# A ternary FFN / long convolution layer on eight cores: fused abs-sum, two transpose buffers, and an earlier activation load

**Trace summary.** One profiled execution on the slowest core, in us unless ns is written; L12 is line 12 of the kernel. 1 busy time (PEld: TensorE's weight loads), 2 busy tenths in 40 slices (PEclk: granted clock), 3 DMA queues, 4 the chain that ended last, 5 costly groups with the idle time before them and its releaser, 6 DMA issues. The chain is left out here.

```text
span 13080.7 us, 91388 instructions; the slowest of 8 cores (12943.9 to 13080.7 us)
## 1 busy us (share of the span) xinstructions
PE 6967.9 (53%) x29647; PEld 3079.2 (24%) x30210; DVE 4473.0 (34%) x8346; ACT 2262.4 (17%) x2093; POOL 439.5 (3%) x646
## 2 busy tenths in 40 slices
PE   0000566665766576633334444445766666666666
PEld 0000223222323232222221111112322223222223
DVE  3431333343334333445452121213323333333233
ACT  1110122222322232200000111111112111211121
POOL 0000000000000000012220000000000000000000
PEclk9999888887888888865556677777888888888888
DMA  2333444444444444432223223224344444444444
GB/s 84 104 104 92 132 141 137 135 133 128 127 145 134 137 130 135 133 90 70 88 69 100 65 60 87 63 59 140 123 132 135 136 128 132 135 134 130 132 132 113
DMA packets 1143405, 1499.00 MB, mean 115 GB/s; under 512 B 1026520, under 2 KB 1026521, under 8 KB 1091996
## 3 DMA queue, kind: packets, MB, share of 16 engines
q1 hardware_dynamic: 72236, 1009.10, 20.9%
q10 hardware_dynamic: 1006912, 250.01, 11.4%
q0 software_dynamic: 63792, 234.00, 6.1%
HBM read 1076.71 MB, written 166.46 MB: 95 GB/s over the span
## 5 line engine op out<-in xcount | busy, mean ns | idle before, releaser
L552 PE MATMUL pp<-f_wb,f_q1T 128*128 128x512 bf16 x8028 | 3202.4, 399 | 2550.6 <-DMA f_wb<-wuT 866.7
L553 PE MATMUL pp<-f_wb,f_q1T 128*128 128x512 bf16 x8027 | 3192.2, 398 | 48.6 <-DVE f_x L635 32.7
L631 PE MATMUL pp<-f_wb,f_qT 128*128 128x512 bf16 x8030 | 1827.4, 388 | 757.5 <-DVE f_pr L558 748.1
L558 DVE SCALAR_TENSOR_TENSOR f_pr<-pp,f_au,f_sl 128x1024 bf16<-128x1024 f32 x512 | 657.2, 1284 | 3560.0 <-ACT f_sl L556 3560.0
L552 PEld LDWEIGHTS pp<-f_wb,f_q1T 128*128 128x128 bf16 x8192 | 834.7, 102 | 3692.4 <-issue 2819.6
L631 PEld LDWEIGHTS pp<-f_wb,f_qT 128*128 128x128 bf16 x8192 | 814.5, 100 | 1770.2 <-issue 847.7
L556 ACT ACTIVATE f_sl<-pp,f_ag 128x1024 bf16<-128x1024 f32 x512 | 570.0, 1113 | 3299.9 <-PE pp L553 2510.6
L553 PEld LDWEIGHTS pp<-f_wb,f_q1T 128*128 128x128 bf16 x8192 | 832.0, 102 | 1046.7 <-issue 168.5
L583 ACT ACTIVATE f_sv<-f_pr,p_mag,f_s 128x1024 f32<-128x1024 bf16 x512 | 635.0, 1240 | 1185.1 <-DVE f_s L575 756.4
L899 PE MATMUL pp<-a_w,a_pT 128*128 128x512 bf16 x1004 | 374.2, 550 | 757.1 <-DMA a_pT<-a_gg 754.3
L584 DVE TENSOR_SCALAR f_pr<-f_sv 128x1024 bf16<-128x1024 f32 x512 | 355.3, 694 | 671.3 <-ACT f_sv L583 671.3
(11 more groups left out here) (169 smaller groups left out, 4425.5 us busy)
## 6 DMA issues: line engine op xcount, KB each, us to landing
f_wb<-wgT SPq DMA_DIRECT2D x128, 2048.0 KB, 11.8
f_wb<-wuT SPq DMA_DIRECT2D x128, 2048.0 KB, 17.9
f_wb<-wdT SPq DMA_DIRECT2D x64, 4096.0 KB, 12.5
c_tp<-kpad POOLq DMA_DIRECT2D x256, 256.0 KB, 3.9
f_x<-x SPq DMA_DIRECT2D x16, 2048.0 KB, 17.0
x1b<-f_x POOLq DMA_DIRECT2D x64, 512.0 KB, 4.6
a_x<-x1b SPq DMA_DIRECT2D x8, 4096.0 KB, 12.8
x2b<-a_x POOLq DMA_DIRECT2D x64, 512.0 KB, 2.9
```

The costliest lines, as they stand in the source:

```text
L552: mm1 = s.do("tensor", lambda e, l=lhs, rh=rhs_g, p=pg, h=half, j=j: e.matmul(p[:, h * 512:(h + 1) * 512], l, rh, start=(j == 0), stop=(j ...
L553: mmt = s.do("tensor", lambda e, l=lhs, rh=rhs_u, p=pu, h=half, j=j: e.matmul(p[:, h * 512:(h + 1) * 512], l, rh, start=(j == 0), stop=(j ...
L558: pv1 = s.do("vector", lambda e, p=pu, c0=c0, pc=pcol: e.scalar_tensor_tensor(out=s_pr[:, pc:pc + 1024], in0=p[:, :], scalar=st_au[:, c0:c ...
L631: last_mm = s.do("tensor", lambda e, q=r * 4 + ib, k=k, p=pd, h=half, i2=i2: e.matmul(p[:, h * 512:(h + 1) * 512], s_qTl[q][:, k * 128:(k ...
```

**Starting point.**

| what | value |
|---|---|
| time, median of 2 runs | 13071.85 us (13046.59 to 13097.11) |
| profiled execution | 13082.19 us |
| its span, slowest core (core 4) | 13080.7 us; the other cores 12943.9 to 13055.7 us |
| mean granted TensorE clock, by core | 0.804 to 0.808 of full speed |
| busy in the span | TensorE 53%, VectorE 34%, ScalarE 17% |
| load of w_up (16.8 MB), 430 to 470 us | 313 GB/s |
| 1370 to 5500 us, most of the first FFN | granted clock 0.83, 134 GB/s |
| 9000 to 13080 us, the second FFN | granted clock 0.84, 131 GB/s |

**Reference program.**

```python
def _weight_quant(w):
    scale = 1.0 / jnp.clip(jnp.mean(jnp.abs(w)), 1e-05)
    return jnp.clip(jnp.round(w * scale), -1.0, 1.0) / scale
...
def _act_quant(x):
    scale = 127.0 / jnp.clip(jnp.max(jnp.abs(x), axis=-1, keepdims=True), 1e-05)
    return jnp.clip(jnp.round(x * scale), -128.0, 127.0) / scale
...
def _bitlinear(x, w):
    return jnp.einsum('bsi,oi->bso', _act_quant(x), _weight_quant(w))
...
# ffn: HIDDEN = 1024, INNER = 4096
gate = jax.nn.silu(_bitlinear(x, w_gate)); up = _bitlinear(x, w_up)
return _bitlinear(gate * up, w_down)
...
# the layer
x = x + 0.5 * ffn(layernorm(x))
x = x + attn(layernorm(x))       # long convolution, two gelu projections, one output projection
x = x + 0.5 * ffn(layernorm(x))
```

**Modification.** It has five parts. In `quant_weight`, ScalarE's Abs also writes the sum of its row, and VectorE's separate sum goes. The ternary value is made by two VectorE operations in place of three, the second writing bf16 directly. The bf16 tile has two buffers, used in turn, and the first operation no longer waits for the transpose before or for the slab's store. In `buildB` the delayed `emit_ln` comes after the odd rows of the first two quarters and not after the even ones. In the main loop the load of the next block's x is issued before both halves of w_down and not behind them.

```diff
-            w_qb = sb0("w_qb", [128, H], BF16)
+            w_qb = [sb0("w_qb", [128, H], BF16), sb0("w_qb2", [128, H], BF16)]
...
-                        a = s.do("scalar", lambda e, cl=cl: e.activation(w_sq[:, :], w_full[:, cl:cl + H], AF.Abs), [tl[i]] + ([rt[-1]] if rt else []), "sv")
-                        b = s.do("vector", lambda e, k=i * nseg + seg: e.reduce_sum(w_acc[:, k:k + 1], w_sq[:, :], AX), [a], "vv")
-                        rt.append(b)
+                        a = s.do("scalar", lambda e, cl=cl, k=i * nseg + seg: e.activation(w_sq[:, :], w_full[:, cl:cl + H], AF.Abs, accum_out=w_acc[:, k:k + 1]), [tl[i]] + ([rt[-1]] if rt else []), "sv")
+                        rt.append(a)
...
-                        a = s.do("vector", lambda e, cl=cl: e.tensor_scalar(out=w_ca[:, :], in0=w_full[:, cl:cl + H], scalar1=w_thr[:, 0:1], scalar2=None, op0=ALU.is_ge), [g1] + ([prev_slab] if prev_slab else []) + last_trs, "vv")
-                        b = s.do("vector", lambda e, cl=cl: e.scalar_tensor_tensor(out=w_ca[:, :], in0=w_full[:, cl:cl + H], scalar=w_thr[:, 1:2], in1=w_ca[:, :], op0=ALU.is_le, op1=ALU.subtract), [a, g2], "vv")
-                        bq = s.do("vector", lambda e: e.tensor_scalar(out=w_qb[:, :], in0=w_ca[:, :], scalar1=-1.0, scalar2=None, op0=ALU.mult), [b], "vv")
+                        qb = w_qb[gtile[0] % 2]
+                        qb_w = qb_trs[gtile[0] % 2]
+                        gtile[0] += 1
+                        a = s.do("vector", lambda e, cl=cl: e.tensor_scalar(out=w_ca[:, :], in0=w_full[:, cl:cl + H], scalar1=w_thr[:, 1:2], scalar2=None, op0=ALU.is_le), [g2] + last_bq_l, "vv")
+                        b = s.do("vector", lambda e, cl=cl, qb=qb: e.scalar_tensor_tensor(out=qb[:, :], in0=w_full[:, cl:cl + H], scalar=w_thr[:, 0:1], in1=w_ca[:, :], op0=ALU.is_ge, op1=ALU.subtract), [a, g1] + (qb_w if qb_w else []) + carry, "vv")
...
                         trs.append(s.dma("scalar",
                                    AP(w_slab, islot * 128, [[8192, 128], [1024, 8], [1, 128]]),
-                                   AP(w_qb, 0, [[1024, 128], [128, 8], [1, 128]]),
-                                   [bq] + ([prev_slab] if prev_slab else []) + carry, tr=True))
+                                   AP(qb, 0, [[1024, 128], [128, 8], [1, 128]]),
+                                   [b] + ([prev_slab] if prev_slab else []) + carry, tr=True))
+                        qb_trs[gtile[0] % 2 ^ 1] = trs[-1:]
...
-                            if oq <= 1 and pending_ln and r % 2 == 0:
+                            if oq <= 1 and pending_ln and r % 2 == 1:
                                 pending_ln.pop(0)()
...
                     buildB(m, [0, 1, 2])
+                    if m + 1 < NM2:
+                        buildA_load(m + 1)
                     twd1 = s.dma("sync", AP(s_wb, 0, [[4 * 8192, 128], [1, 16384]]),
...
                                  [wslot_tok[2], wslot_tok[3]])
-                    if m + 1 < NM2:
-                        buildA_load(m + 1)
                     rounds(m, 2)
```

More of the change, by code:

```diff
@@ L371, in quant_weight @@
                 last_bq = None
+                last_bq_l = list(carry)
+                qb_trs = {0: list(carry), 1: list(carry)}
                 last_trs = []
@@ L378, in quant_weight @@
                               [(t, seg) for t in range(n_tiles)]) for seg in range(nseg)]
+                gtile = [0]
                 for goff, pdim, pairs in gspec:
@@ L382, in quant_weight @@
                         cl = i * n_cols + seg * H
-                        a = s.do("vector", lambda e, cl=cl: e.tensor_scalar(out=w_ca[:, :], in0=w_full[:, cl:cl + H], scalar1=w_thr[:, 0:1], scalar2=None, op0=ALU.is_ge), [g1] + ([prev_slab] if prev_slab else []) + last_trs, "vv")
-                        b = s.do("vector", lambda e, cl=cl: e.scalar_tensor_tensor(out=w_ca[:, :], in0=w_full[:, cl:cl + H], scalar=w_thr[:, 1:2], in1=w_ca[:, :], op0=ALU.is_le, op1=ALU.subtract), [a, g2], "vv")
-                        bq = s.do("vector", lambda e: e.tensor_scalar(out=w_qb[:, :], in0=w_ca[:, :], scalar1=-1.0, scalar2=None, op0=ALU.mult), [b], "vv")
-                        last_bq = bq
+                        qb = w_qb[gtile[0] % 2]
[3 more added lines that the diff above has]
+                        b = s.do("vector", lambda e, cl=cl, qb=qb: e.scalar_tensor_tensor(out=qb[:, :], in0=w_full[:, cl:cl + H], scalar=w_thr[:, 0:1], in1=w_ca[:, :], op0=ALU.is_ge, op1=ALU.subtract), [a, g1] + (qb_w if qb_w else []) + carry, "vv")
+                        last_bq = b
+                        last_bq_l = [b]
                         trs.append(s.dma("scalar",
                                    AP(w_slab, islot * 128, [[8192, 128], [1024, 8], [1, 128]]),
-                                   AP(w_qb, 0, [[1024, 128], [128, 8], [1, 128]]),
-                                   [bq] + ([prev_slab] if prev_slab else []) + carry, tr=True))
+                                   AP(qb, 0, [[1024, 128], [128, 8], [1, 128]]),
+                                   [b] + ([prev_slab] if prev_slab else []) + carry, tr=True))
+                        qb_trs[gtile[0] % 2 ^ 1] = trs[-1:]
                         last_trs = trs[-1:]
```

**Effect.** New time over old: 0.956, so faster.

The kernel after takes 12521.26 us (median of 11 runs, 12462.3 to 12570.75), the kernel before in the same comparison 13082.98 us (median of 10 runs). The ratio is 0.956, with a 95% interval of 0.952 to 0.959, so the change saves about 562 us. The forecast was 12450 us, with a range of 12320 to 12640 us.

A forecast was written before the change was run, and what follows sets the result against it. Two stretches bound the time: the weight stage, with TensorE nearly idle, and the FFN wait for the SiLU before the down projection. 90 + 345 + 208 = 643 us saved, less 20, gives 12450 us; range 12320 to 12640.

The forecast's parts named there:

- The fused sum: Weight stage's abs pass: 42 us per weight, not about 77; two weights save some 27 us, the first 35: 90 us.
- The ternary pass: Weight stage: two buffers and two VectorE operations give 2.3 us per tile, not 6.33; 12 groups save about 345 us.
- The way to the other side: Ending within 2% (about 12850 us): two-buffer transposes no faster, FFN wait back at the next weight load; chance 0.05.
- The x load: Each FFN: loading x earlier shortens transposes before the SiLU that the down projection awaits; 30 blocks save about 208 us.
- the 6.9 us: FFN: transposes before the next SiLU take 21.21 us with the x load behind them, 14.28 us in the last block.
- Clock and delayed loads: Whole kernel: 20 us taken off for clock a denser TensorE may lose and earlier loads that delay others.
- The moved layer norm pieces: Shifted layer norm pieces in `buildB`: priced at nothing.

**Why the prediction was right, and which term of it was too large.**

The main cause of the 562 us is the weight stage, which ended 453 us earlier: with the three changes of that stage alone the kernel took 12646.16 us against 13070.92, a ratio of 0.967. There two chains were broken up: the tile that ScalarE and VectorE handed to and fro for the sum of absolute values, and the tile that had to be transposed by DMA before VectorE could start on the next. Put apart by undoing one part at a time: with one bf16 buffer in place of two the first FFN began 180 us later, and with the separate sum 96 us later. The 177 us that remain of the 453 are a difference, not a run. They go to VectorE's two operations in place of three together with its first operation no longer waiting for the transpose and the slab's store; these two were not put apart.

**The fused sum, 90 us forecast.** Right: 96 us with the sum undone alone. For w_gate, loaded during the table work, the pass from the first Abs to the first ternary operation fell from 85.7 us (113.1 to 198.8) to 42.4 us (113.1 to 155.5). For w_up and w_down the load is the bound, as forecast: from the first load to the first ternary operation the passes take 58.5 us (269.8 to 328.3) and 62.7 us (441.0 to 503.7); before, they took 86.3 us (430.9 to 517.2) and 90.0 us (748.7 to 838.7). The saving of 27 us for each was partly luck: the forecast put the pass before at 77 us and the load at 54 us, which makes 23, and the passes came out longer than these figures both before and after.

**The ternary pass, 345 us forecast.** Right: 12 slabs (eight transposed tiles each) at 27.5 us in place of 58.0 us are 366 us less. The forecast of 2.3 us a tile is what the trace after shows (2.32 us). The reason given held: with two buffers the 3.1 us from issue to landing of a transpose are hidden, and the tile goes at the pace of VectorE, 0.75 + 1.28 us and handovers. With two operations but one buffer a tile took 4.6 us: the transpose was in the chain again. The way to the other side that was named, transposes that follow one another no faster from two buffers, did not come about.

**The x load, 208 us forecast.** The mechanism was right and the size too large. The forecast held that the load of the next block's x, issued just behind the second half of w_down, stretches the DMA transposes that stand ahead of the last SiLUs on ScalarE's queue, and so TensorE's wait before the down projection. That is right: this wait fell from 748.5 to 600.9 us over 32 blocks, and the FFNs became shorter by 59 and 63 us. The step that was mis-sized is "the 6.9 us lie on the path. [...] 30 blocks save about 208 us". The 6.9 us were the difference of just two transposes' spells on one core, 21.21 us in a middle block and 14.28 us in the last. The view of ScalarE's waits in the second FFN before shows what kind of block the first was (line, what for, us in total, times, longest):

```profile
ACT f_sl L556 <- DMA f_qT<-f_pr: 335.5, 30, 21.9
```

The SiLU after those 21.21 us had stood still for 21.94 us, the longest such wait of the whole FFN; in the 15 blocks with an x load the wait at this place was 17.3 us in the mean. The block without one was not typical either: its SiLU waited 14.88 us, while in the second FFN after the mean was 12.8 us. The two misreadings cancelled in part. Over both FFNs the down projection's wait fell by 147.6 us, 4.9 us for each of 30 blocks. In time, the early load alone in the kernel before saved 138 us (13070.92 to 12932.51, ratio 0.990), and all of the change 125 us beyond the changes of the weight stage alone (12646.16 to 12521.26). So this term was 70 to 83 us too large, which is about what separates the 12450 us forecast from 12521 us.

Two theories of why the early load helps were open: the transposes share the DMA engines with it, or x is there sooner for the next block's layer norm. With the load held back until after the last SiLU product, 20 us later than before and not earlier, the kernel took 12945.91 us, ratio 0.992 (0.988 to 0.995), beside 0.990 (0.987 to 0.993) with the load early, and the wait fell to 610.5 us in the same way. The first theory stands. In the DMA view the same 4224 packets of four transposes run beside 6.29 MB of SyncE's loads before and 4.19 MB after, and the engines go idle some 10 us sooner. While the loads ran, 198 packets of transposes got through in 14 us beside 202 of loads; once they were over, 3603 followed in 4 us (one middle block of the kernel before). The Trainium skill, "DMA: Bandwidth & Descriptors", section "Queues, rings and completion order", says that each DMA engine takes its queues in turn, a packet at a time; this trace agrees, with about one small packet of a transpose (1.05 MB in 4224) for each large packet of a load (4.24 MB in 202).

**Clock and delayed loads, 20 us taken off.** No run shows this term. TensorE's busy time was 6967.9 us before and 6964.3 after, so no loss of clock shows, and the gate matmuls' idle time for tiles of w_up, 866.7 us before, was 831.0 after. The views by stretch (length, busy us and count of TensorE, its weight loads, VectorE, ScalarE, GpSimd, then granted clock, DMA share, GB/s) give for the weight stage's end, the first and the second FFN before

```profile
1060.00:1370.00 310.00, 0.00 (x0) 0.00 (x0) 32.22 (x68) 6.46 (x7) 21.82 (x25) 1.00 0.42 123
1370.00:5639.00 4269.00, 2813.92 (x12042) 1236.07 (x12288) 1604.98 (x2773) 1117.04 (x1042) 70.83 (x130) 0.83 0.44 134
8837.00:13080.00 4243.00, 2812.15 (x12047) 1236.19 (x12289) 1430.06 (x2370) 809.39 (x736) 34.60 (x65) 0.83 0.44 131
```

and for the two FFNs after

```profile
921.00:5100.00 4179.00, 2811.68 (x12042) 1235.15 (x12288) 1605.31 (x2773) 1117.24 (x1042) 69.17 (x128) 0.84 0.46 134
8300.00:12460.00 4160.00, 2818.19 (x12058) 1237.34 (x12304) 1432.29 (x2372) 811.38 (x738) 34.66 (x65) 0.84 0.44 134
```

The granted clock of the FFNs, a mean between the levels of 2.4 and 1.2 GHz, is 0.83 before and 0.84 after; a hundredth is the last digit of the view, and over a slightly shorter stretch the second FFN before shows 0.84 too. The mean over the span fell from 0.804 to 0.802, and that is no loss: some 450 us at 1.00, in which TensorE did next to nothing, went out of the mean.

**The moved layer norm pieces, priced at nothing.** Nothing in the runs speaks against it: the weight stage alone (0.967) and the early load alone (0.990) multiply to 0.958, all of the change is 0.956 (0.952 to 0.959), and the second FFN, which has no such pieces, gained as much as the first. They were not tried alone. The first FFN took 4143.6 us with the early load and the pieces unmoved, 4151.2 with all of the change, and 4117.4 with all of it but the second buffer, so an effect of some 30 us either way would hide in the spread.

**What to carry to other kernels.**

A stage in which an engine hands a single buffer to and fro with another engine or a DMA costs the sum of both for each tile, and no row of busy time shows it: read the start-to-start distance of one instruction in the timeline, and see how it changes with a second buffer. A bulk load is best issued when nothing small and urgent is on the DMA engines; moving it earlier or later served equally well here. Size a gain that recurs from the wait over all its occurrences, not from one picked from the timeline, since the one that catches the eye is a long one; and what remains of the wait afterwards cannot be read from a single occurrence either.

**What the runs showed of the hardware that was not expected.**

A DMA transpose of a 128 x 1024 bf16 tile holds ScalarE's queue for about 1.25 us when the engines are free (four take 5.4 us). Beside 4.19 MB of SyncE's loads four took 12 to 17 us in the traces here, beside 6.29 MB 16 to 23 us, and the next activation of ScalarE waited nearly all that time (21.94 us in the longest case). The issue of a transpose on a compute engine's queue is thus not a fixed price; it rises with what other queues move, since beside the loads a transpose's packets of about 250 bytes get through only about one for each load packet of 21 KB (198 beside 202 in 14 us).

The sum that ScalarE makes beside an Abs of 128 x 1024 values leaves the Abs at 1056 ns; reading it out is an instruction of its own, 186 ns.
